# Gated delta: two moves in the order of VectorE's work per head

## The edit

VectorE's loop over heads gets another order. The second running product of the decay (`accumulate_decay(n, 1)`) moves from behind the two scalings of head `h` to before them. The convolution of K of head `m` (`conv_taps(m, 1)`) moves from behind the four additions of the output projection to between the first and the second. No instruction is added or taken away, and the other engines' programs are as before.

```diff
                     if front:
                         accumulate_decay(n, 0)
+                        accumulate_decay(n, 1)
                     if this:
                         scale_w0(h, 0)
                         scale_w0(h, 1)
-                    if front:
-                        accumulate_decay(n, 1)
                     if front:
                         use_gram(n, 0)
                         use_gram(n, 1)
...
                     if ahead:
                         conv_taps(m, 0)
                     if this:
-                        for q in range(4):
-                            add_out(h, q)
+                        add_out(h, 0)
                     if ahead:
                         conv_taps(m, 1)
+                    if this:
+                        for q in range(1, 4):
+                            add_out(h, q)
```

## The program it belongs to

```python
# 4 x 256 tokens, 16 key heads x 2 value heads, 128 wide
mixed = silu(causal_conv4(concat(q, k, v)))          # taps per channel
q, k  = l2norm(q) * DK**-0.5, l2norm(k)
g     = -exp(A_log) * softplus(a + dt_bias); beta = sigmoid(b)
def step(state, (qt, kt, vt, gt, bt)):
    state = state * exp(gt)
    pred  = einsum('bhk,bhkv->bhv', kt, state)
    delta = (vt - pred) * bt
    state = state + kt[..., None] * delta[..., None, :]
    return state, einsum('bhk,bhkv->bhv', qt, state)
core = rmsnorm(core) * norm_weight * silu(z)
x = x + core.reshape(B, S, VAL_DIM) @ W_out
```

## The kernel as it stood

| | |
|---|---|
| time, median of 3 runs | 1679.18 us (1677.97 to 1687.87) |
| the profiled execution's own time | 1688.05 us |
| its span | 1686.1 us |
| PE busy | 1486.8 us (88%) |
| DVE busy | 1170.7 us (69%) |
| ACT busy | 863.5 us (51%) |
| POOL busy | 302.6 us (18%) |
| mean granted TensorE clock | 0.949 of full speed |

### Its profile

The page is one execution under the profiler, slowest core; times in us unless marked ns, Lnnn a source line. Parts: engine busy times, 40 slices in busy tenths (PEclk is TensorE's granted clock), DMA queues, the critical chain, the costliest instruction groups (busy, mean ns, idle before and its releaser), DMA issues. The chain is left out here.

```text
span 1686.1 us, 35665 instructions
## 1 busy us (share of the span) xinstructions
PE 1486.8 (88%) x13960; PEld 1099.7 (65%) x13960; DVE 1170.7 (69%) x2721; ACT 863.5 (51%) x2522; POOL 302.6 (18%) x180
## 2 busy tenths in 40 slices
PE   7788888979836899999999999999999999977993
PEld 6644453467832577676777677677677677766783
DVE  4459746957156688787887888887888787854641
ACT  2136425622413576566566567557557557644232
POOL 1126524713600100100110110110110110110053
PEclk9799989999967899999999999999999999988897
DMA  8000000013731202202202212211221220110455
GB/s 284 1 1 1 1 1 1 2 54 107 163 88 40 53 19 65 70 14 59 69 15 60 67 18 60 64 23 55 65 45 33 64 57 21 52 26 1 132 147 128
DMA packets 164116, 93.69 MB, mean 56 GB/s; under 512 B 110676, under 2 KB 156117, under 8 KB 161645
## 3 DMA queue, kind: packets, MB, share of 16 engines
q1 hardware_dynamic: 157805, 83.02, 17.9%
q0 software_dynamic: 6144, 8.39, 2.9%
HBM read 72.89 MB, written 18.48 MB: 54 GB/s over the span
## 5 line engine op out<-in xcount | busy, mean ns | idle before, releaser
L1990 DVE SCALAR_TENSOR_TENSOR gd_fm<-banks,gd_taps,gd_fm 128x1020 f32<-128x1020 f32 (+2 forms) x192 | 244.2, 1273 | 35.0 <-ACT gd_fm L1794 30.5
L1524 PE MATMUL banks<-normed_t,weights 128*128 128x512 f32 x512 | 241.1, 610 | 15.2 <-PEq L107 8.1
L1976 POOL TENSOR_TENSOR gd_att_t<-gd_gram_q,gd_decay 128x1024 f32<-128x1024 f32 x32 | 75.1, 2367 | 913.7 <-DVE gd_sol L2109 913.7
L1524 PEld LDWEIGHTS banks<-normed_t,weights 128*128 128x128 f32 x512 | 95.4, 194 | 111.3 <-issue 97.7
L345 PE MATMUL banks<-weights,normed_t 128*128 128x256 f32 (+2 forms) x704 | 151.4, 373 | 5.9 <-PEq L107 5.9
L345 PEld LDWEIGHTS banks<-weights,normed_t 128*128 128x128 f32 x704 | 130.7, 201 | 21.8 <-issue 7.0
L1799 ACT ACTIVATE gd_fm<-gd_fm 128x1024 f32<-128x1024 f32 x64 | 66.4, 1073 | 137.3 <-DVE gd_fm L1990 137.3
L883 ACT ACTIVATE soft_probs<-banks,soft_shift 128x128 f32<-128x128 f32 (+1 forms) x256 | 103.8, 425 | 64.1 <-DVE soft_shift L813 63.4
L1794 ACT ACTIVATE gd_fm<-banks,gd_taps 128x1024 f32<-128x1024 f32 x64 | 71.0, 1109 | 91.7 <-PE banks L1524 91.3
L1595 PE MATMUL banks<-gd_w_out_head,gd_spare 128*128 128x256 f32 x512 | 113.3, 379 | 2.6 <-ACT gd_spare L1899 2.6
L1595 PEld LDWEIGHTS banks<-gd_w_out_head,gd_spare 128*128 128x128 f32 x512 | 97.2, 190 | 22.2 <-issue 9.9
(11 more groups left out here) (290 smaller groups left out, 3316.0 us busy)
## 6 DMA issues: line engine op xcount, KB each, us to landing
gd_decay<-decay_rows SPq DMA_DIRECT2D x16, 1024.0 KB, 5.0
moe_w_gu<-in_expert_gu SPq DMA_DIRECT2D x32, 352.0 KB
weights<-in_qkvz SPq DMA_DIRECT2D x16, 512.0 KB, 3.7
moe_w_down<-in_expert_down SPq DMA_DIRECT2D x32, 176.0 KB
token_sums<-consts SPq DMA_DIRECT2D x4, 1152.0 KB
moe_summed<-token_sums SPq DMA_DIRECT2D x16, 256.0 KB, 4.2
weights<-in_qkvz SPq DMA_DIRECT2D x16, 256.0 KB, 5.8
gd_w_out_head<-in_w_out SPq DMA_DIRECT2D x16, 256.0 KB, 5.2
```

The costliest lines, as they stand in the source:

```text
L1524: ins = pe.matmul(ps[:, 4 + 2 * (b % 2) + n, :], w_qkv[:, kk, b * P:(b + 1) * P], c.normed_t[:, kk, n * 512:(n + 1) * 512], start=(kk == 0 ...
L1976: pool.tensor_tensor(att[:, v, :, :], gram_q[:, :, :], decay[:, v, :, :], ALU.mult).then_inc(att_ready, 1)
L1990: ins = dve.scalar_tensor_tensor(out=to[:, :, back:], in0=by_seq(4 + 2 * (b % 2))[:, :, 0:SEQ_LEN - back], scalar=taps[:, h, b, TAPS - 1 - ...
```

## Timing with the edit

The edit saved 1.5% of the run time.

| | before | after |
|---|---|---|
| time, median | 1681.53 us (1677.97 to 1687.87, 4 runs) | 1654.38 us (1650.51 to 1662.89, 4 runs) |
| ratio, 95% interval | 1 | 0.9845 (0.9801 to 0.989) |
| the profiled execution's own time | 1688.05 us | 1662.89 us |
| span | 1686.1 us | 1660.9 us |
| PE busy | 1486.8 us (88%) | 1475.7 us (89%) |

The kernel became 27.15 us faster, 1.6%; by the interval the gain lies between 18 and 33 us. The instructions are the same, 35665 in both traces; what went is waiting.

The account below looks back on a forecast made before the run. TensorE was taken to bound the gated-delta stage; about 1.35 us per head from both moves, over 15 heads, made 20 us, 1679 to 1659 us. The range was 1647 to 1671 us, 8 times in 10.

Parts of the forecast that it names:

- sets the pace: Gated-delta stage: TensorE, nearly back to back, bounds a head of 62.4 us; VectorE idles some 9.7 us per head.
- both of TensorE's waits: Before the fifth Gram product (0.45 us) and the second output product (0.72 us): both vanish, about 1.2 us per head.
- The mean of 1.3: Heads' mean gain from the two vanished waits, whose groups sat idle 9.9 and 10.8 us over all heads.
- the move of K's convolution: Between additions: saves VectorE 1.69 us of waiting, but TensorE, busy until 1015.24, gains only 0.1 to 0.2 us.
- the way to a slower time: Level-4 products come to wait for all four additions; 2 us per head beyond the gain gives about 1690 us.
- The sum of 1.35 us per head: Gated-delta stage, both moves together: about 1.35 us over 15 heads, 20 us, from 1679 to 1659 us.

## Looking back

### Why the prediction was right, and where it was short

The measured cause: TensorE no longer waits for VectorE in the middle of each head. With the second running product moved ahead of the scalings and nothing else changed, the kernel took 1658.39 us against 1682.89 us, 24.5 of the 27.15 us of the whole change, and the stretch of TensorE from the first output products to the turning of V fell from 10.56 to 8.87 us per head.

Point by point:

- The prediction said that TensorE and not VectorE sets the pace in this stage, so that VectorE's idle time is worth something only where TensorE waits for it. For VectorE this held: 35.2 us more of busy time on it, put into the changed kernel where it waits for the level products, left the time at 1654.43 us (1654.38 without). For TensorE it is shown for waits and open for work: with 0.86 us less of TensorE's work per head among the level products the kernel took 1654.32 us (0.981 to 0.9907 of the time before); the heads free of pauses were 0.85 us shorter, but pauses with no engine, DMA or semaphore as releaser took 17.7 us instead of 11.7, and two of the four executions had a lower granted clock, 0.945. With 0.86 us less per head in the z projection it took 1651.85 us (0.9745 to 0.9847), not clear of the changed kernel's 1654.38 us (0.9801 to 0.989) either.
- It said that both of TensorE's waits, for the Gram scalings and for the second scaling, would vanish. They did: from the first whole head on no wait of TensorE for either scaling is left, where there were 30 before, 17.6 us in all.
- It sized them at about 1.2 us per head, 1.3 in the mean. This term was too small: it measured 1.69 us in the head read and 1.70 in the heads' mean. The prediction added the idle times shown (0.45 and 0.72 us), and an idle time is not what a wait costs. In start-to-start times, the first output products held TensorE for 2.39 us with the wait behind them and 1.79 without, 0.60 us for a wait shown as 0.45. The products ahead of the second wait held it for 2.67 us and 1.78 without, 0.89 us for one shown as 0.72. The bars of matmuls in a row overlap by 0.16 us (a bar from 963.04 that lasts 1.95 us, and the next start at 964.83), so an idle time counted from the bar's end is short by as much. Each group behind a wait then took 0.10 us longer itself (0.96 for 0.86, 1.89 for 1.79 us). Together that is the missing half microsecond: 0.60 + 0.89 + 0.10 + 0.10 = 1.69. The mean of 1.3 held a second, smaller slip the other way: of the 9.9 and 10.8 us behind it, one wait of 3.0 us lay ahead of the first whole head and stayed, so the idle times that could go were 1.17 us per head.
- The Trainium skill's page "TensorE: Matmul & The Clock Gate", section "Step-by-step: what each phase is for", says that the drain of one matmul overlaps the fill of the next. The trace fits that: bars in a row overlap by 0.16 us, and behind a wait they do not. The Trainium skill's page "Perfetto Trace Analysis", section "Tensor Engine Instruction (MATMUL, LD_WEIGHTS)", says that the end of a matmul in a profile is an estimate; the 0.16 us are therefore no measure of the drain, and the starts are what was compared here.
- It gave the move of K's convolution 0.1 to 0.2 us of TensorE's time per head. The trace showed 0.16 us, and the move alone took 1682.57 us against 1682.89 us, ratio 1.0006 (0.9981 to 1.0030). VectorE's wait for the level products grew by 46.4 us in that run: the waiting changed its place.
- It named as the way to a slower time that the level-4 products would wait for the later additions. In the head read they did not: the last addition ended 0.72 us before those products began, where 0.4 had been forecast.

The sum of 1.35 us per head gave 1659 us; 1.86 us per head (1.70 and 0.16) over 15 heads is 27.9 us, and 27.15 us were measured, 1654.38 us. That the two agree within a microsecond is closer than the times can bear, with a gain of 18 to 33 us by the interval; the 20 us forecast lie in it too. It is the trace, with 1.70 us in each of 14 heads, that shows the term to be short, and not the time.

### What to carry to other kernels

Move an instruction into another engine's wait only after asking which engine's wait ends last there: of two moves that each saved VectorE some 1.7 us of waiting per head, the one that released TensorE brought 24.5 us and the other nothing that could be measured. Cost a wait of a pipelined engine by the starts of the groups on both sides, compared with the same groups in a row; here the idle time shown was 1.17 of 1.69 us. And once the waits are gone, look anew before cutting work: with 0.86 us per head cut from the z projection, a wait for the copies of the solved blocks came up at nine places, up to 1.11 us.

### What was not expected of the hardware

In the long runs of 64-row products TensorE pauses in some heads for 0.3 to 3 us with no semaphore, DMA or engine as releaser. The longest of the changed kernel, and what followed it:

```profile
1183.86 0.28 PE L1617 MATMUL banks<-gd_yx,gd_m 64*64 64x64 f32 x5
1187.11 0.48 PE L1617 MATMUL banks<-gd_yx,gd_m 64*64 64x64 f32 x3 [2.96 <-issue]
1187.52 3.78 PE L1524 MATMUL banks<-normed_t,weights 128*128 128x512 f32 x4
```

The DMA records tell what ends these pauses. Between 600 and 1465 us the changed kernel has 75 transfers of 16 KB in a queue that the profile calls "instruction" (q8). The pause above ended 1.45 us after one that took from 1184.69 to 1185.66 us. In the seven traces of this case there are 78 pauses of 0.4 us or more in that stretch, and each of them ended 1.2 to 1.6 us after such a transfer had landed, although the transfers come only every 8 us or so (the median between two starts). So TensorE most likely waited for its next instructions. The Trainium skill's page "Runtime: NRT & Kernel Launch", section "Instruction fetch mechanics", says that an engine's instructions are streamed in blocks of 16 KiB over a DMA queue of their own, mostly hidden. The trace agrees: 11 of the 75 transfers in the changed kernel have a pause of 0.4 us or more behind them. No run changed these transfers alone, and why some of them come late is open.

A pause can also cost more than its length. From 1186.6 us, within the one above, to 1193.4 us the granted clock was 0.50 of full speed (1.2 GHz), and behind the pause the four 512-column records took 3.78 us instead of 1.98. All seven falls of the clock to that level between 600 and 1465 us, in seven traces, began 1.7 to 3.6 us after the start of a pause of 1.2 to 3.0 us; other pauses of that length, one of 2.64 us among them, had none. What the heads took beyond the shortest one, 21.0 us over 14 heads in the changed kernel and 27.4 us with 0.86 us per head less of long matmuls beside those products, holds both, the pauses and the slower stretches, in one execution of each.
